# Routing in a mixture-of-experts kernel: the top-2 choice in fewer operations with temporaries in PSUM, three z slots, and merged routing operations

### What does this kernel compute?

```
ys = cond / sqrt(256);  d = rsqrt(einsum('bi,io->bo', ys*ys, w*w) + 1e-8)
z = einsum('bsi,io->bso', x * ys[:, None, :], w) * d[:, None, :]
logits = einsum('bsd,de->bse', z, Wr) + br
route_w = softmax(logits);  _, topk_idx = top_k(route_w, 2)
mask = one_hot(topk_idx, 8).sum(-2)
routed = route_w * mask;  routed = routed / routed.sum(-1, keepdims=True)
h = relu(einsum('bsd,edh->ebsh', z, W1) + b1)
out = x + einsum('bse,ebsd->bsd', routed, einsum('ebsh,ehd->ebsd', h, W2) + b2)
```

### What was edited?

**The choice** has 17 steps (pick_step) on a group, all in the iteration behind the group's own: `PICK[u]` are the two or three steps behind the eviction of batch u, and behind the last eviction come the 17 of group 3. The best expert is found from the logits less their maximum, not from the softmax, and only the two chosen exponentials are normalised. Four temporaries (prefer_ps, bias_ps, tie_ps, rest_ps) lie in PSUM bank 3; two are filled once.

**Three z slots** remain, so TensorE waits for an eviction two (u = 0, 1) or three batches back.

**Routing on VectorE**: `first` and `second` are one tile, picks, and mine, place and the two hot products are made for both choices at once; col_hot is one operation for all 16 groups, issued behind the fourth row_hot; the block counts (past, ended, blocks_to, n_blocks, block_expert) come behind the last row_hot. **ScalarE** makes col_of (four copies, before its first away) and copies partial 128 columns at a time, with the weight that col_hot carried as its scale. **GpSimd** has no routing work left and gathers the first two blocks straight from idx_all, without the copy to idx_get. **SyncE** stores the z of groups 0 to 2 before the biases and weights, where it stored 0 and 1.

```diff
-    N_BEST = 10
-    N_NEXT = 12
+    N_PICK = 17
+    FAR = -3.0e38
-        NZ = 8 // ST
+        NZ = 3
+        BACK = [2 if u < U % NZ else NZ for u in range(U)]
+        pick_ps = bank[3].rearrange("p (k n e) -> p k n e", k=4, e=E)
+        prefer_ps, bias_ps, tie_ps, rest_ps = [pick_ps[:, k] for k in range(4)]
-            for g in range(NG - 2):
+            for g in range(NG - 1):
                 store_z(g)
-            for g in range(NG - 2, NG):
-                store_z(g)
+            store_z(NG - 1)
-            pool.wait_ge(s_colj, 1)
-            for g in range(POOL_COLS):
-                pool.tensor_scalar(col_hot[:, g, :], iota_col[:], col_j[:, g:g + 1], weight_j[:, g:g + 1],
-                                   ALU.is_equal, ALU.mult).then_inc(s_colhot, 1)
+            def gather_static(b):
+                for q in range(Q):
+                    pool.indirect_dma_start(
+                        out=z_row[:, q, :], out_offset=None, in_=z_rows,
+                        in_offset=bass.IndirectOffsetOnAxis(ap=idx_all[:, b * Q + q:b * Q + q + 1], axis=0)
+                    ).then_inc(s_get, 16)
...
-                act.activation(partial[:, i * 512:(i + 1) * 512], part_ps[i], ACT.Copy).then_inc(s_psb, 1)
+                for g in range(i * BG, (i + 1) * BG):
+                    act.activation(partial[:, g * P:(g + 1) * P], part_ps[i][:, (g % BG) * P:(g % BG + 1) * P],
+                                   ACT.Copy, scale=weight_j[:, g:g + 1]).then_inc(s_psb, 1)
+            act.wait_ge(s_block, N_COLUMNS)
+            for o in range(2):
+                for half in range(2):
+                    act.activation(col_of[:, :, half, :, o], by_tile(columns), ACT.Copy,
+                                   bias=float(o)).then_inc(s_colof, 1)
...
+            def pick_step(n, g):
+                tiles = ds(g * GT, GT)
+                first_g, second_g = picks[:, 0, tiles, :], picks[:, 1, tiles, :]
+                chosen_g = chosen[:, :, tiles].rearrange("p e n -> p n e")
...
+                if n == 1:
+                    ins = dve.tensor_tensor(out=rest_ps, in0=z_all[:, tiles, D:ZW], in1=bias_ps, op=ALU.add)
+                if n == 2:
+                    ins = dve.tensor_reduce(top[:], rest_ps, AX.X, ALU.max)
+                if n == 3:
+                    ins = dve.tensor_tensor(out=logit[:], in0=rest_ps, in1=over_e(top), op=ALU.subtract)
+                if n == 4:
+                    ins = dve.scalar_tensor_tensor(out=tie_ps, in0=logit[:], scalar=0.0, in1=prefer_ps,
+                                                   op0=ALU.is_ge, op1=ALU.mult)
+                if n == 5:
+                    ins = dve.tensor_reduce(best[:], tie_ps, AX.X, ALU.max)
+                if n == 6:
+                    ins = dve.tensor_tensor(out=first_g, in0=tie_ps, in1=over_e(best), op=ALU.is_equal)
+                if n == 7:
+                    ins = dve.scalar_tensor_tensor(out=rest_ps, in0=first_g, scalar=FAR, in1=logit[:],
+                                                   op0=ALU.mult, op1=ALU.add)
+                if n == 8:
+                    ins = dve.tensor_reduce(top2[:], rest_ps, AX.X, ALU.max)
+                if n == 9:
+                    ins = dve.tensor_tensor(out=tie_ps, in0=rest_ps, in1=over_e(top2), op=ALU.is_equal)
+                if n == 10:
+                    ins = dve.tensor_tensor(out=rest_ps, in0=tie_ps, in1=prefer_g, op=ALU.mult)
+                if n == 11:
+                    ins = dve.tensor_reduce(best2[:], rest_ps, AX.X, ALU.max)
+                if n == 12:
+                    ins = dve.tensor_tensor(out=tie_ps, in0=rest_ps, in1=over_e(best2), op=ALU.is_equal)
+                if n == 13:
+                    dve.tensor_tensor(out=chosen_g, in0=tie_ps, in1=first_g, op=ALU.add).then_inc(s_chosen, 1)
+                    ins = dve.tensor_copy(second_g, tie_ps)
+                if n == 14:
+                    dve.wait_ge(s_exp, g + 1)
+                    dve.wait_ge(s_chosen, g + 1)
+                    ins = dve.tensor_tensor(out=rest_ps, in0=expo[:], in1=chosen_g, op=ALU.mult)
+                if n == 15:
+                    ins = dve.tensor_reduce(total2[:], rest_ps, AX.X, ALU.add)
+                if n == 16:
+                    ins = dve.reciprocal(inv2[:], total2[:])
+                if n == 17:
+                    ins = dve.tensor_tensor(out=z_all[:, tiles, D:ZW], in0=rest_ps, in1=over_e(inv2), op=ALU.mult)
+                ins.then_inc(s_pick, 1)
+            PICK = ((1, 2), (3, 4), (5, 6), (7, 8), (9, 10), (11, 12), (13, 14), (15, 16, 17))
...
+            signal(dve.tensor_tensor(out=mine[:], in0=picks[:], in1=rank[:].unsqueeze(1).to_broadcast([P, TOPK, NT, E]),
+                                     op=ALU.mult), s_place)
+            signal(dve.tensor_reduce(place[:], mine[:], AX.X, ALU.add), s_place)
...
+                if n == 3:
+                    dve.wait_ge(s_colj, 1)
+                    dve.tensor_tensor(out=col_hot[:], in0=iota_col[:].unsqueeze(1).to_broadcast([P, NTG, NSC]),
+                                      in1=col_j[:].unsqueeze(2).to_broadcast([P, NTG, NSC]),
+                                      op=ALU.is_equal).then_inc(s_colhot, 1)
...
-                    pe.wait_ge(s_z, i * U + u - NZ + 1)
+                    pe.wait_ge(s_z, i * U + u - BACK[u] + 1)
```

More of the change, by code:

```diff
@@ L129, in bass_adaln_moe_ffn @@
         logit = sb("logit", [P, GT, E], f32)
-        tie = sb("tie", [P, GT, E], f32)
+        expo = sb("expo", [P, GT, E], f32)
         top = sb("top", [P, GT], f32)
-        inv = sb("inv", [P, GT], f32)
         best = sb("best", [P, GT], f32)
-        rest = sb("rest", [P, GT, E], f32)
-        tie2 = sb("tie2", [P, GT, E], f32)
         top2 = sb("top2", [P, GT], f32)
+        best2 = sb("best2", [P, GT], f32)
+        total2 = sb("total2", [P, GT], f32)
         inv2 = sb("inv2", [P, GT], f32)
[L138 to L143, removed]
+        picks = sb("picks", [P, TOPK, NT, E], f32)
         prefer = sb("prefer", [P, E], f32)
@@ L190, in bass_adaln_moe_ffn @@
         rank = sb("rank", [P, NT, E], f32, stage_r)
-        mine = [sb(f"mine{k}", [P, NT, E], f32, stage_r) for k in range(TOPK)]
+        mine = sb("mine", [P, TOPK, NT, E], f32, stage_r)
         hot = sb("hot", [P, TOPK, NT, 2, E, 2], bf16, stage_r)
@@ L715, in best_step @@
[L715 to L761, removed]
@@ L830, in _ @@
                                      in1=steps[:].unsqueeze(1).to_broadcast([P, E, NJ]), op=ALU.is_gt), s_block)
+            last(s_place)
+            signal(dve.tensor_tensor(out=rank[:], in0=by_tile(rank_ps), in1=by_tile(rest_i), op=ALU.add), s_place)
+            last(s_block)
+            signal(dve.tensor_reduce(nb_e[:], more[:], AX.X, ALU.add), s_block)
+            last(s_place)
+            signal(dve.tensor_tensor(out=mine[:], in0=picks[:], in1=rank[:].unsqueeze(1).to_broadcast([P, TOPK, NT, E]),
+                                     op=ALU.mult), s_place)
+            last(s_block)
+            signal(dve.tensor_tensor_scan(nb_end[:], ones[:, 0:E], nb_e[:], 0.0, ALU.mult, ALU.add), s_block)
             dve.tensor_single_scalar(col_i[:], seen_i[:], P.bit_length() - 1,
@@ L833, in _ @@
             last(s_block)
-            signal(dve.tensor_reduce(nb_e[:], more[:], AX.X, ALU.add), s_block)
+            signal(dve.tensor_tensor(out=col_e[:], in0=nb_end[:], in1=nb_e[:], op=ALU.subtract), s_block)
             last(s_place)
-            signal(dve.tensor_tensor(out=rank[:], in0=by_tile(rank_ps), in1=by_tile(rest_i), op=ALU.add), s_place)
+            signal(dve.tensor_reduce(place[:], mine[:], AX.X, ALU.add), s_place)
+            dve.wait_ge(s_col, 1)
             last(s_block)
-            signal(dve.tensor_tensor_scan(nb_end[:], ones[:, 0:E], nb_e[:], 0.0, ALU.mult, ALU.add), s_block)
@@ L840, in _ @@
-            last(s_place)
-            signal(dve.tensor_tensor(out=mine[0][:], in0=first[:], in1=rank[:], op=ALU.mult), s_place)
-            last(s_block)
-            signal(dve.tensor_tensor(out=past[:], in0=blocks[:].unsqueeze(2).to_broadcast([P, MAXB + 1, E]),
-                                     in1=nb_end[:].unsqueeze(1).to_broadcast([P, MAXB + 1, E]), op=ALU.is_ge), s_block)
-            dve.tensor_copy(blocks_to[:], nb_end[:]).then_inc(s_blocks, 1)
-            dve.tensor_copy(n_blocks[:, 0:1], nb_end[:, E - 1:E]).then_inc(s_blocks, 1)
@@ L848, in _ @@
-            dve.tensor_scalar(n_blocks[:, 1:2], nb_end[:, E - 1:E], -1.0, None, ALU.add).then_inc(s_blocks, 1)
-            last(s_place)
-            signal(dve.tensor_reduce(place[:, 0, :], mine[0][:], AX.X, ALU.add), s_place)
-            last(s_block)
-            signal(dve.tensor_reduce(ended[:], past[:], AX.X, ALU.add), s_block)
-            signal(dve.tensor_tensor(out=col_e[:], in0=nb_end[:], in1=nb_e[:], op=ALU.subtract), s_block)
-            signal(dve.tensor_tensor(out=mine[1][:], in0=second[:], in1=rank[:], op=ALU.mult), s_place)
@@ L857, in _ @@
-            last(s_block)
```

(12 more changed lines are left out.)

107 lines of the change are left out of this document (49 added, 58 removed).

### What did one profiled run look like?

One profiled execution on the slowest core, in us unless ns is written; L12 is line 12 of the kernel. 1 busy time (PEld: TensorE's weight loads), 2 busy tenths in 40 slices (PEclk: granted clock), 3 DMA queues, 4 the chain that ended last, 5 costly groups with the idle time before them and its releaser, 6 DMA issues.

```text
span 987.3 us, 21633 instructions
## 1 busy us (share of the span) xinstructions
PE 901.5 (91%) x6492; PEld 889.9 (90%) x6492; DVE 778.9 (79%) x1480; ACT 552.5 (56%) x950; POOL 540.8 (55%) x480
## 2 busy tenths in 40 slices
PE   5970259999999999999999999999999999999993
PEld 4970149999999999999999999999999999999993
DVE  3699737788887888878888888888888888888883
ACT  5850735565655656556565565555655556555561
POOL 5870834465564655646556465564655646556462
PEclk9995569999999999999999999999999999999997
DMA  7838752225233422342325223342343323523222
GB/s 245 313 129 302 235 193 49 43 43 139 37 48 87 85 50 41 55 123 43 54 36 130 48 43 54 77 89 48 43 87 87 47 49 43 140 33 47 49 42 22
DMA packets 47436, 87.13 MB, mean 88 GB/s; under 512 B 6592, under 2 KB 33760, under 8 KB 46656
## 3 DMA queue, kind: packets, MB, share of 16 engines
q0 software_dynamic: 27360, 38.36, 24.0%
q1 hardware_dynamic: 20064, 48.63, 14.5%
HBM read 59.00 MB, written 36.35 MB: 97 GB/s over the span
## 4 chain that ended last, share of the span: by engine, by line
PE 86%; issue 6%; POOL 2%; DVE 2%; DMA 2%; ACT 0%; DVEq 0%; POOLq 0%; SPq 0%; ACTq 0%
PE psum L1121 14%; PE psum L1123 13%; PE psum L1108 13%; PE psum L1109 13%; PE psum L1122 13%; PE psum L1110 13%; PE psum L1088 3%; POOL col_hot L453 1%; DMA x_buf<-in_xT 1%; PE psum L1016 1%; DMA z_row<-z_rows,idx_get 1%; PE psum L1017 1%; PE psum L1018 1%; POOL z_row L467 0%; POOL out L480 0%
## 5 line engine op out<-in xcount | busy, mean ns | idle before, releaser
L605 ACT ACTIVATE h<-psum,b_all 128x384 f32<-128x384 f32 x376 | 218.4, 581 | 326.8 <-PE psum L1110 254.9
L1123 PE MATMUL psum<-w_hi,h_lo 128*128 128x256 f32 x1128 | 317.7, 282 | 0.0
L1121 PE MATMUL psum<-w_hi,h_hi 128*128 128x256 f32 x1128 | 317.4, 281 | 0.0
L1122 PE MATMUL psum<-w_lo,h_hi 128*128 128x256 f32 x1128 | 317.3, 281 | 0.0
L480 POOL DMA_INDIRECT out<-y,idx_put x141 | 269.4, 1911 | 67.6 <-POOL idx_put L476 37.2
L1108 PE MATMUL psum<-z_hi,w_hi 128*128 128x384 f32 x752 | 259.7, 345 | 1.3 <-DVE z_lo L926 1.3
L1109 PE MATMUL psum<-z_lo,w_hi 128*128 128x384 f32 x752 | 255.1, 339 | 0.0
L1110 PE MATMUL psum<-z_hi,w_lo 128*128 128x384 f32 x752 | 254.7, 339 | 0.0
L920 DVE TENSOR_TENSOR w_lo<-raw,w_hi 128x1024 fp32r<-128x1024 f32 x190 | 233.0, 1227 | 26.7 <-ACT w_hi L589 26.7
L963 DVE TENSOR_TENSOR h_lo<-h,h_hi 128x384 fp32r<-128x384 f32 x376 | 210.0, 559 | 13.0
L467 POOL DMA_INDIRECT z_row<-z_rows,idx_get x144 | 178.3, 1238 | 69.4 <-POOL idx_get L463 38.3
(11 more groups left out here) (144 smaller groups left out, 653.7 us busy)
## 6 DMA issues: line engine op xcount, KB each, us to landing
raw<-in_experts SPq DMA_DIRECT2D x32, 512.0 KB, 3.9
z_rows<-z_all SPq DMA_DIRECT2D x4, 2112.0 KB, 14.8
x_buf<-in_xT SPq DMA_DIRECT2D x16, 512.0 KB, 7.7
d_rep<-d_rows SPq DMA_DIRECT2D x4, 1056.0 KB, 9.7
z_row<-z_rows,idx_get POOLq DMA_INDIRECT x144, 2.8
out<-y,idx_put POOLq DMA_INDIRECT x141, 3.9
b_all<-in_b SPq DMA_DIRECT2D x1, 1024.0 KB, 9.0
z_rows<-zero SPq DMA_DIRECT2D x3, 132.0 KB, 15.1
```

What stands on the lines that cost most here:

```text
L605: act.activation(h[c % NHP][:], h_ps[c % NHP][:, 0:TB], ACT.Relu, bias=b1_all[:, ds(e, 1), c]).then_inc(s_relu, 1)
L1121: pe.matmul(yp, hi, w2(w_hi, c), start=(c == 0), stop=False)
L1122: pe.matmul(yp, hi, w2(w_lo, c), start=False, stop=False)
L1123: ins = pe.matmul(yp, lo, w2(w_hi, c), start=False, stop=(c == HC - 1))
```

### How long did it take before?

| | us |
|---|---|
| median of 3 runs | 988.41 (987.13 to 988.42) |
| span of the profiled execution | 987.3 |
| of these: PE busy | 901.5 (91%) |
| DVE busy | 778.9 (79%) |
| ACT busy | 552.5 (56%) |
| POOL busy | 540.8 (55%) |
| PE's granted clock, mean | 0.961 |

### What happened to the run time?

Change in run time: -1.8%.

The changed kernel takes 970.23 us (969.64 to 970.41, four runs) against 988.27 beside it; the ratio is 0.982, 95% interval 0.9806 to 0.9833. Forecast were 968.8 us, with 963 to 975 as the range. The span of the profiled execution is 968.6 us, 18.7 less than before; the medians lie 18.0 apart.

| | before | after | gain | forecast |
|---|---|---|---|---|
| end of the last z eviction | 78.04 | 69.82 | 8.2 | 8.1 |
| from there to the scan | 10.3 | 7.1 | 3.2 | 3.5 |
| from the scan to the finished table | 39.1 | 32.8 | 6.3 | 7.6 |
| from the table to the first block matmul | 10.7 | 9.4 | 1.3 | 0.4 |
| the blocks, to the end of the span | 849.2 | 849.5 | -0.3 | 0 |

The account below looks back on a forecast made before the run. Everything is decided in the first 138 us: projection, the choice's tail, and routing with its chain on POOL. Gains of 11.6 up to the scan, 7.6 routing and 0.4 POOL sum to 19.6; 987.3 - 19.6 + 1.1 = 968.8 us, range 963 to 975.

Parts of the forecast that it names:

- The bound of the projection: Projection's second half: DVE sets the pace, since its steps reading two SBUF tiles last until POOL's x_lo ends; 1.38 against 0.29 us.
- Rival 2: Projection: steps writing PSUM or reading one SBUF tile are held by POOL anyway; only the tail gains, 977 us; chance 0.07.
- PE as the pace, with stalls of 0.3 at two boundaries: Projection: PE at 1.49 us a batch sets the pace, stalling 0.3 us at each of two iteration boundaries where DVE is late.
- just keeps up: Projection: an iteration of evictions and choice steps costs DVE 12.0 us against PE's 11.9.
- The price of a PSUM operand: Choice steps on DVE: no surcharge for PSUM operands, though between nothing and 0.08 us a step, or 0.31, was possible.
- Rivals 1 and 4: Choice: each PSUM step costs 0.08 us more, about 972, chance 0.13; or writes dear enough to hold PE up, chance 0.03.
- The tail: Last eviction to scan: three steps (0.9 us), then the last group's 17 (5.9 us), with the scan starting at 76.7.
- The routing: Scan to finished table: ACT becomes the longest, table done 31.5 us after the scan instead of 39.1, gain 7.6 us.
- The gather: First gather on POOL: indices taken without a copy save 0.20 us plus part of the issue, 0.4 us in all.
- The z stores: Stores of z before the first gather: end between 102 and 109 us, gather issued at 109, so hidden, but barely.

### Why was the prediction right?

**The bound of the projection** was read rightly. A step that reads two SBUF tiles beside POOL's x_lo waits for it, one with a PSUM operand doesn't; with the temporaries back in SBUF the whole 8 us are lost (2.5 of them because three slots are then too few). The Trainium skill (SBUF — State Buffer, section "SBUF: two separate sides") has the rule: a DVE operation with two SBUF inputs and a GpSimd operation that reads SBUF exclude each other on a shared pair of ports. The rows agree, 1.44 against 0.30 for step 10. Rival 2, that the steps are held all the same, is refuted.

**PE as the pace, with stalls of 0.3 at two boundaries:** 0.45 and 0.18. The last eviction was forecast at 69.9 and ended at 69.82, but so close an agreement is luck. Batch 15 was to start at 43.19 as before and started at 42.26, since d_rep came 0.93 us earlier in that execution; from there the last eviction took 27.6 us where 26.7 was put. Of these 0.9 us, 0.5 are at the end: it was to follow its matmuls by 0.8 us, and ended 1.3 behind them (68.49 to 69.82), because DVE was still in steps 13 and 14. That DVE "just keeps up" was right apart from that end, and it fits that three slots do no harm here. PE's wait for the first eviction (1.56 us, to 23.78) was absorbed, as forecast: batch 7 starts 7.1 us behind that eviction (30.15 and 23.02), as before (31.00 and 23.95). But where DVE is late the missing slot costs 2.5 us. No run has four slots with the temporaries in PSUM.

**The price of a PSUM operand** was taken as nothing. The PSUM steps on 128x128 take 0.28 to 0.30 us without a hold, reads and writes, as SBUF steps do alone. Steps 13 and 14 take more, but that is hardly PSUM's doing: in the tail the add, the copy and step 14 take 0.72, 0.49 and 0.39, and at the end of the projection 0.73, 0.49 and 0.38, where they take 0.72, 0.43 and 0.38 with the temporaries in SBUF. Rivals 1 and 4 needed 0.08 and 0.38 more in every step. The surcharge of 62 cycles that the Trainium skill gives (VectorE: DVE Perf Modes, section on the TRN2 errata) isn't in these rows.

**The tail** was to bring the scan at 76.7, and it came at 76.92, by the same luck with d_rep. From the last eviction it took 7.1 us where 6.8 was put. Most of the rest is step 13: its add and copy take 0.87 us together (74.67 to 75.54), where 0.63 was put.

**The routing** is the term that was mis-sized, 6.3 for 7.6. neg_row came 7.35 us behind the scan (7.4 forecast), the first row_hot at 10.1 (10.1), a small set of partial copies took 1.1 (1.2). But the four col_of were put at 2.1 us on ACT, by a contiguous copy of the same size, and took 4.09. ACT sets the end, so this went into the sum in full; what follows came out 0.7 shorter than put, among it the sets of partial (1.03 in the chain, where 1.2 was put). The prediction had the place right (ACT as the longest, col_of at its head) and the price of a copy with strides wrong. The consequence, which it didn't see, is in PE's timelines, before and after:
```profile
105.11 1.05 PE L1073 MATMUL psum<-row_hot,hot 128*32 128x128 bf16 x32 [5.34 <-ACT hot L574]
```
```profile
93.87 1.27 PE L1035 MATMUL psum<-row_hot,hot 128*32 128x128 bf16 x40 [5.01 <-ACT hot L582]
```
The one-hot products start 16.95 us behind the scan, where they started 16.80 behind it before. What the merging and reordering saved on DVE up to there was lost again on ACT, and nearly all of the routing's gain is that of col_hot leaving POOL.

**The gather** gained 1.3 where 0.4 was taken, and the bounds (0.2 to 0.8) didn't hold the result either: the term counted the copy and its issue and forgot the transfers behind it, which meet DVE's w_lo at another moment. That the sum came so near is luck in part: the routing was put 1.3 too high, the gather 0.9 too low, and the early d_rep covers 0.9 of the projection. The z stores did not become the bound; the gather waited for idx_all.

### What carries over to other kernels?

When two engines hold each other up, look for the operand form that escapes: here a temporary in PSUM instead of SBUF took a step from 1.44 to 0.30 us with nothing else changed. Where two executions differ before the part that was changed, count each stage from an event that both share. Work moved to an idle engine is priced by a row of that engine with the same access pattern, not only the same size, and the price counts in full if the engine becomes the longest. When an early part of a chain gets shorter, follow to the first point where another engine joins: if that point hasn't moved, the saving is gone.

### What did the runs show of the hardware that was not expected?

- ScalarE pays for a strided write of two-byte elements. 512 of them 64 bytes apart (read in order) take 2.2 us, 4 bytes apart (read with a stride of 256 bytes) 1.0 us, contiguous as in partial before (read from PSUM) 0.6. VectorE makes the copy with the 4-byte steps in 0.5.
- GpSimd beside an unbroken row of two-input VectorE operations isn't always shut out to the end: it took 3.6 and 3.5 us for an operation in one kernel and 9.74 in another, where it needs 0.9 alone.
- In the first block's gather, an indirect transfer's issue on GpSimd that begins inside one of VectorE's w_lo (1.2 us, two SBUF inputs) ends 0.8 to 1.0 us behind that w_lo, and so takes 1.0 to 1.9 us: 1.01 in the changed kernel, 1.42 with three groups on ACT, 1.59 before, 1.91 with the copy of the indices. So shifting a gather by a quarter of a microsecond moved the end by 1.1.
